# First experts' results stored by slot and summed in the linear attention, image by image

## The edit

The first experts' results are no longer scattered. Each slot tile is stored as it stands by a plain DMA from SyncE, and the slot numbers of every token are kept. `combine` is gone for them: in the linear attention GpSimd gathers each image's result rows by slot (four indirect DMAs an image: two tiles, two choices), VectorE adds them with their weights to T and takes mean and variance of the two tiles, and ScalarE makes the reciprocal deviation (logarithm, then exponential) and the shift, one to four images ahead of the projections. The norm of all tokens at the start of the linear attention is gone. The weight split moves into the first experts, one piece in every four slot tiles, with the low part on VectorE in place of GpSimd. In both experts the indirect DMAs take their rows straight from the routing's tables, with GpSimd's loop written out, and VectorE's copies of the rows are gone.

```diff
--- before.py
+++ after.py
+def written_out(stages, items):
+    lags = [lag for lag, _ in stages]
+    for s in range(min(lags), items + max(lags)):
+        for lag, body in stages:
+            if 0 <= s - lag < items:
+                body(Step(0, s - lag, 4), s == lag, s - lag == items - 1)
...
+        self.by_slot = not self.split
+        if self.by_slot:
+            self.slots = k.sb(f"{tag}_slots", [P, self.TOP, TILES], U32)
+        rows = self.SLOT_TILES * P if self.by_slot else TOK * self.TOP
...
-    def load(self, sp):
-        sp.sem_inc(self.low_ready, 2)
-        def body(at, first, last):
-            sp.wait_ge(self.low_ready, at.n + 1)
-            sp.dma_start(self.raw[:, at.b, :], self.piece(self.dram, at)).then_inc(self.loaded[at.b], 16)
-        pipeline(sp, [(0, body)], N, 2)
+    def piece(self, w, j):
+        return w[:, j // 2, (j % 2) * self.moe.F:(j % 2 + 1) * self.moe.F]
+    def load(self, sp, j):
+        if j >= 2:
+            sp.wait_ge(self.low_ready, j - 1)
+        sp.dma_start(self.raw[:, j % 2, :], self.piece(self.dram, j)).then_inc(self.loaded[j % 2], 16)
     def high(self, act):
         def body(at, first, last):
-            act.wait_ge(self.loaded[at.b], 16 * (at.round + 1))
-            self.nc.scalar.activation(self.piece(self.moe.w_high, at), self.raw[:, at.b, :],
-                                      ACT.Copy).then_inc(self.high_ready, 1)
+            j = at.n // self.EVERY
+            if at.n % self.EVERY == 0 and j < self.pieces:
+                act.wait_ge(self.loaded[j % 2], 16 * (j // 2 + 1))
+                self.nc.scalar.activation(self.piece(self.moe.w_high, j), self.raw[:, j % 2, :],
+                                          ACT.Copy).then_inc(self.high_ready, 1)
         return body
-    def low(self, pool):
+    def low(self, dve):
         def body(at, first, last):
-            pool.wait_ge(self.high_ready, at.n + 1)
-            self.nc.gpsimd.tensor_tensor(self.piece(self.moe.w_low, at), self.raw[:, at.b, :],
-                                         self.piece(self.moe.w_high, at), ALU.subtract).then_inc(self.low_ready, 1)
+            j = at.n // self.EVERY
+            if at.n % self.EVERY == 2 and j < self.pieces:
+                dve.wait_ge(self.high_ready, j + 1)
+                self.nc.vector.tensor_tensor(self.piece(self.moe.w_low, j), self.raw[:, j % 2, :],
+                                             self.piece(self.moe.w_high, j), ALU.subtract).then_inc(self.low_ready, 1)
         return body
...
 def linear_attention: gpsimd
-            pipeline(pool, [(0, add_output), (0, split.low(pool))], N, 2)
+            def gather(m, t):
+                if m >= 4 and t == 0:
+                    pool.wait_ge(ys_read, m - 3)
+                for c in range(moe.TOP):
+                    nc.gpsimd.indirect_dma_start(
+                        ys[:, m % 4, t, c, :], None, moe.y_dram,
+                        bass.IndirectOffsetOnAxis(ap=moe.slots[:, c, 2 * m + t:2 * m + t + 1],
+                                                  axis=0)).then_inc(ys_in[m % 4], 16)
+            def add_output(n):
+                pool.wait_ge(heads_ready, n + 3)
+                t = T[:, 2 * n:2 * n + 2, :]
+                nc.gpsimd.tensor_tensor(t, t, heads[:, n % 2], ALU.add).then_inc(tok_ready, 1)
+            for m in range(2):
+                for t in range(2):
+                    gather(m, t)
+            for m in range(N + 6):
+                if m + 2 < N:
+                    for t in range(2):
+                        gather(m + 2, t)
+                if m >= 6:
+                    add_output(m - 6)
 linear_attention: scalar
-            norm_on_scalar(act)
+            nc.scalar.preload_act_table_set("natural_log_exp_and_others")
...
+            def norm_factors(at, first, last):
+                act.wait_ge(var_ready, at.n + 1)
+                nc.scalar.activation(log_var[:], mean_var[:, at.b4, :, 1], ACT.Ln, bias=top.eps5[:]).then_inc(log_ready, 1)
+                act.wait_ge(log_ready, at.n + 1)
+                nc.scalar.activation(rstd[:, at.b4, :], log_var[:], ACT.Exp, scale=-0.5).then_inc(rstd_ready, 1)
+                act.wait_ge(rstd_ready, at.n + 1)
+                for t in range(2):
+                    ins = nc.scalar.activation(shift[:, at.b4, t:t + 1], neg_mean[:, at.b4, t:t + 1], ACT.Copy,
+                                               scale=rstd[:, at.b4, t:t + 1])
+                ins.then_inc(ln_ready, 1)
             def normed(at, first, last):
+                act.wait_ge(ln_ready, at.n + 1)
                 act.wait_ge(xT_ps, at.n + 1)
                 for t in range(2):
-                    tile = 2 * at.n + t
                     ins = nc.scalar.activation(
-                        xn[:, at.b, t, :], T[:, bass.ds(tile, 1), :].rearrange("p t c -> p (t c)"), ACT.Identity,
-                        bias=shift[:, bass.ds(tile, 1)], scale=top.ln_rstd[:, bass.ds(tile, 1)])
+                        xn[:, at.b, t, :], T[:, bass.ds(2 * at.n + t, 1), :].rearrange("p t c -> p (t c)"), ACT.Identity,
+                        bias=shift[:, at.b4, t:t + 1], scale=rstd[:, at.b4, t:t + 1])
                 ins.then_inc(xn_ready, 1)
...
-            pipeline(act, [(-2, normed), (-1, transposed), (0, parts), (1, split.high(act))], N, 2)
+            pipeline(act, [(-1, transposed), (-3, norm_factors), (-2, normed), (0, parts)], N, 4)
 linear_attention: vector
-            norm_on_vector(dve)
...
+            def moe_output(at, first, last):
+                of_tile = lambda t: T[:, bass.ds(2 * at.n + t, 1), :].rearrange("p t c -> p (t c)")
+                dve.wait_ge(ys_in[at.b4], 16 * 2 * moe.TOP * (at.round + 1))
+                for c in range(moe.TOP):
+                    for t in range(2):
+                        ins = nc.vector.scalar_tensor_tensor(
+                            of_tile(t), ys[:, at.b4, t, c, :], moe.weight[:, c, bass.ds(2 * at.n + t, 1)], of_tile(t),
+                            ALU.mult, ALU.add)
+                    ins.then_inc((first_added, ys_read)[c], 1)
+                    dve.wait_ge((first_added, ys_read)[c], at.n + 1)
+                for t in range(2):
+                    ins = nc.vector.bn_stats(stats[:, t, :], of_tile(t))
+                ins.then_inc(stats_ready, 1)
+                dve.wait_ge(stats_ready, at.n + 1)
+                if at.reuses:
+                    dve.wait_ge(ln_ready, (at + -4).n + 1)
+                for t in range(2):
+                    ins = nc.vector.bn_aggr(mean_var[:, at.b4, t, :], stats[:, t, :])
+                ins.then_inc(aggregated, 1)
+                dve.wait_ge(aggregated, at.n + 1)
+                nc.vector.tensor_scalar(neg_mean[:, at.b4, :], mean_var[:, at.b4, :, 0], -1.0, None,
+                                        ALU.mult).then_inc(var_ready, 1)
...
-            pipeline(dve, [(2, normalise), (0, features), (1, sums), (3, statistics)], N, 2)
+            pipeline(dve, [(-4, moe_output), (2, normalise), (0, features), (1, sums), (3, statistics)], N, 4)
 route
+            if moe.by_slot:
+                nc.vector.tensor_copy(moe.slots[:], slot[:])
...
 experts: gpsimd
-            def gather(at, first, last):
-                wait_apart(pool, xg_ps, at.n + 1, passed)
-                wait_apart(pool, from_ready, at.n + 1, passed)
+            def gather(n):
+                pool.wait_ge(xg_ps, n + 1)
                 nc.gpsimd.indirect_dma_start(
-                    xg[:, at.b4, :], None, moe.xn_dram,
-                    bass.IndirectOffsetOnAxis(ap=from_row[:, at.b4, :], axis=0)).then_inc(gathered[at.b4], 16)
-            def scatter(at, first, last):
-                wait_apart(pool, to_ready, at.n + 1, passed)
-                wait_apart(pool, y_ready, at.n + 3, passed)
+                    xg[:, n % 4, :], None, moe.xn_dram,
+                    bass.IndirectOffsetOnAxis(ap=moe.gather[:, n:n + 1], axis=0)).then_inc(gathered[n % 4], 16)
+            def scatter(n):
+                pool.wait_ge(y_ready, n + 3)
                 nc.gpsimd.indirect_dma_start(
-                    moe.y_dram, bass.IndirectOffsetOnAxis(ap=to_row[:, at.b4, :], axis=0),
-                    y[:, at.b4, :], None, bounds_check=TOK * moe.TOP - 1,
-                    oob_is_err=False).then_inc(scattered[at.b4], 16)
-            pipeline(pool, [(-3, gather), (2, scatter)], SLOT_TILES)
+                    moe.y_dram, bass.IndirectOffsetOnAxis(ap=moe.scatter[:, n:n + 1], axis=0),
+                    y[:, n % 4, :], None, bounds_check=TOK * moe.TOP - 1,
+                    oob_is_err=False).then_inc(scattered[n % 4], 16)
+            for step in range(-3, SLOT_TILES + 2):
+                if step + 3 < SLOT_TILES:
+                    gather(step + 3)
+                if step >= 2 and not moe.by_slot:
+                    scatter(step - 2)
             for b in range(4):
                 pool.wait_ge(scattered[b], 16 * ((SLOT_TILES - b + 3) // 4))
+        if moe.by_slot:
```

(99 more changed lines are left out.)

## The program it belongs to

```python
def _ln_t(v, eps=1e-05):
    m = jnp.mean(v, axis=-1, keepdims=True)
    s = jnp.var(v, axis=-1, keepdims=True)
    return (v - m) / jnp.sqrt(s + eps)
...
x = x + _L0_conv_ref(_gn(x), ...)
x = x + _L1_conv_ref(_gn(x))
t = _to_tokens(x)                        # 16 images x 256 tokens x 128 channels
t = t + _L2_attn_ref(_ln_t(t), ...)      # softmax attention
t = t + _L2_ffn_ref(_ln_t(t), ...)       # first experts: 8 experts, top 2, hidden 256
t = t + _L3_attn_ref(_ln_t(t), ...)      # linear attention (elu + 1), per image
t = t + _L3_ffn_ref(_ln_t(t), ...)       # second experts: 8 experts, top 2, hidden 512
x = _from_tokens(t, x)
```

## Where the time went without the edit

| | |
|---|---|
| time, median of 3 | 988.92 us |
| the profiled execution, its span | 994.43 us, 992.7 us |
| busy over the span: TensorE, VectorE, ScalarE, GpSimd | 77%, 53%, 48%, 48% |
| first experts (first to last result copy) | 395.5 to 575.3 us |
| `combine` of the first experts (first add to last add) | 586.1 to 605 us |
| linear attention, norm of the tokens (first to last) | 608.8 to 664.5 us |
| second experts, about | 720 to 970 us |

### Profiler output for the unedited kernel

How to read it: one execution, slowest core, us unless ns; L and a number is a source line. 1 busy time by engine, 2 the same in 40 slices (tenths; PEclk the granted TensorE clock), 3 DMA queues, 4 the chain that set the end, 5 groups by cost and what they waited for, 6 DMA issues and landing times. The chain is left out here.

```text
span 992.7 us, 20241 instructions
## 1 busy us (share of the span) xinstructions
PE 769.0 (77%) x4782; PEld 566.1 (57%) x4783; DVE 521.2 (53%) x1689; ACT 474.6 (48%) x1149; POOL 480.4 (48%) x507
## 2 busy tenths in 40 slices
PE   3796969899898838888888713777389999999970
PEld 1575946666665626444444402665268888888860
DVE  6587935776764475333333245566664333333436
ACT  2894426677774324343433344873144444444424
POOL 5000456667661002777777732443015666666744
PEclk9899877999996756999999965997559999999995
DMA  2001000000000410111111140123101111111117
GB/s 95 1 0 21 1 1 2 1 0 0 0 2 1 164 49 16 46 50 48 49 50 50 43 175 29 54 70 122 74 11 34 42 41 42 42 43 39 45 23 254
DMA packets 24312, 45.39 MB, mean 46 GB/s; under 512 B 7316, under 2 KB 12892, under 8 KB 23889
## 3 DMA queue, kind: packets, MB, share of 16 engines
q1 hardware_dynamic: 15184, 27.20, 8.0%
q0 software_dynamic: 9088, 17.72, 6.2%
HBM read 30.21 MB, written 15.60 MB: 46 GB/s over the span
## 5 line engine op out<-in xcount | busy, mean ns | idle before, releaser
L1056 DVE TENSOR_REDUCE negmax<-ps 128x2 f32<-128x512 f32 x128 | 82.5, 688 | 60.6 <-PE ps L892 59.7
L1731 POOL DMA_INDIRECT f_xg<-f_normed,f_from_row x71 | 69.2, 975 | 83.9 <-DVE f_from_row L1855 61.6
L1731 POOL DMA_INDIRECT d_xg<-d_normed,d_from_row x71 | 69.3, 976 | 79.9 <-DVE d_from_row L1855 58.5
L1815 ACT ACTIVATE f_silu<-ps 128x512 f32<-128x512 f32 x71 | 42.4, 598 | 127.1 <-PE ps L1783 127.1
L1738 POOL DMA_INDIRECT f_results<-f_y,f_to_row x71 | 71.9, 1012 | 57.4 <-issue 29.9
L799 ACT ACTIVATE prob<-ps 128x512 f32<-128x512 f32 x128 | 69.6, 598 | 44.4 <-PE ps L911 44.4
L1849 DVE TENSOR_TENSOR f_xgT_low<-ps,f_xgT 128x128 fp32r<-128x128 f32 x71 | 20.7, 292 | 133.4 <-ACT f_xgT L1819 133.4
L1738 POOL DMA_INDIRECT d_results<-d_y,d_to_row x71 | 71.8, 1011 | 26.3 <-issue 20.9
L1777 PE MATMUL ps<-d_w_in,d_xgT 128*128 x142 | 77.7, 629 | 3.7 <-ACT d_xgT L1819 1.5
L1798 PE MATMUL ps<-f_w_out,f_hT 128*128 x568 | 75.2, 275 | 0.6 <-DVE f_y L1843 0.6
L1798 PEld LDWEIGHTS ps<-f_w_out,f_hT 128*128 128x128 f32 x568 | 69.0, 192 | 1.0 <-issue 0.8
(11 more groups left out here) (359 smaller groups left out, 2064.2 us busy)
## 6 DMA issues: line engine op xcount, KB each, us to landing
d_ys<-d_results SPq DMA_DIRECT2D x8, 512.0 KB, 6.6
raw_weights<-in_f_in SPq DMA_DIRECT2D x16, 256.0 KB, 2.8
f_ys<-f_results SPq DMA_DIRECT2D x8, 512.0 KB, 7.3
X<-in_x SPq DMA_DIRECT2D x4, 512.0 KB, 5.7
d_normed<-X SPq DMA_DIRECT2D x8, 256.0 KB, 2.2
d_w_in<-in_d_in SPq DMA_DIRECT2D x1, 2048.0 KB, 7.9
f_normed<-X SPq DMA_DIRECT2D x8, 256.0 KB, 2.0
f_w_out<-in_f_out SPq DMA_DIRECT2D x1, 2048.0 KB, 7.7
```

The source lines that it names most:

```text
L1056: nc.vector.tensor_reduce(negmax[:, :, h // HG, col:col + 1], ps[:, 2 + h % 2, :].rearrange("p (t k) -> p t k", t=2), AX_X, ALU.max, negat ...
L1731: nc.gpsimd.indirect_dma_start(xg[:, at.b4, :], None, moe.xn_dram, bass.IndirectOffsetOnAxis(ap=from_row[:, at.b4, :], axis=0)).then_inc(g ...
L1815: nc.scalar.activation(silu[:, at.b, :], GATE(at.b), ACT.Silu).then_inc(silu_ready, 1)
```

## A guess before measuring

GpSimd was taken to bound the first experts before the change and TensorE after it. About 25 us gained there, less 15 us given back in the linear attention, made about 10 us off: 979 us, range 965 to 996 us.

## Measured

Change in run time: -3.0%.

The changed kernel takes 957.03 us in the median of 4 executions (954.41 to 963.99), 0.970 of the time before (95% interval 0.966 to 0.974): faster by some 32 us. The kernel before stands at 989.21 us with a fourth execution. Two of the seven executions of the kernel before that ran beside the experiments were in a slower state at a lower clock, and the ratios leave those two out. The forecast was 979 us, between 965 and 996 us.

A forecast was written before the change was run, and what follows sets the result against it.

The forecast's parts named there:

- GpSimd sets the pace of the first experts, TensorE will after the change: First experts: GpSimd's 2.59 us a slot tile falls to about 1.3 us without the scatter, so TensorE becomes the bound.
- The tile will take 2.2 to 2.25 us, so about 25 us are gained: First experts: TensorE, 34.91 us busy in 40, sets the tile; 0.35 us less on 71 tiles, about 25 us.
- The weight pieces, now in every fourth tile, fit into idle time: First experts: pieces of about 0.65 us on ScalarE and on VectorE in every fourth tile fit into idle time there.
- The linear attention gives 15 us back: Last result of the first experts to end of linear attention: about 114 us against 99, 15 us longer.
- the sum had 114: Linear attention: 6 us to first gather, 24 to fifth image's rows, 12 images at 5.5, 4 at 3.6, tail 4.
- The image's period: Linear attention: rises from 3.8 to about 5.5 us, with GpSimd at 4.9 to 5.6 and VectorE at 5.2 to 5.5.
- Routing and the second experts don't change by more than a microsecond or two: Routing and second experts: bound by TensorE, so they should change by no more than a microsecond or two.
- The way to the other side, 996 us: Linear attention: gathers keep 1.3 us, TensorE loses full clock, image 6.8 us, some 32 us growth; slower by over 1%: 0.20.

## Looking back

### Why the prediction was right in direction and wrong in size

The main cause of the gain is that GpSimd no longer issues the first experts' scatter. In the profiled executions of the two kernels the first experts got 41.9 us shorter and the stretch behind them, with the linear attention, 20.1 us longer. With the scatter alone put back into the changed kernel, a slot tile (128 result rows of one expert) took 2.54 us in place of 1.96 and the kernel 998.3 us in place of 957.0. The written-out loops without the row copies, put alone into the kernel before, left the tile at 2.54 us (2.57 before) and gained nothing.

- *GpSimd sets the pace of the first experts, TensorE will after the change.* Right. Before, GpSimd was full with a gather of 0.97 us, a scatter of 1.01 us and 0.3 us of issue before each. Afterwards it waits about 1 us a tile for TensorE, which is busy 39.2 us of 40.

- *The tile will take 2.2 to 2.25 us, so about 25 us are gained.* This is the step that failed. The tile takes 1.96 us, and the stage shrank by 42 us, 17 us more than forecast. TensorE's busy time of 34.91 us in 40, over 15.6 tiles, is 2.24 us a tile; it was read as TensorE's work. With the scatter put back it read 2.16 us again for the same products, against 1.92 us in the changed kernel, where TensorE hardly waits. So the busy share of a TensorE that stops in every tile overstates its work. Two parts of the difference can be read off the rows, the first two of before, the others of after:

```profile
500.40 0.33 PE L1770 MATMUL ps<-ident,d_xg 128*128 128x128 f32 x1 [0.47 <-DMA d_xg<-d_normed,d_from_row]
500.64 0.43 PE L1791 MATMUL ps<-ident,d_h 128*128 128x128 f32 x2
...
459.27 1.12 PE L1859 MATMUL ps<-d_w_in,d_xgT 128*128 x2
460.23 0.27 PE L1852 MATMUL ps<-ident,d_xg 128*128 128x128 f32 x1
460.34 0.38 PE L1873 MATMUL ps<-ident,d_h 128*128 128x128 f32 x2
```

  Behind a stop the first transposes stood 0.24 us apart in place of 0.11. And where TensorE doesn't stop, the next product starts 0.16 us before the recorded end of the last one (460.23 against 460.39 us); before a stop that tail counts in full. The Trainium skill warns of this measure on its page "Perfetto Trace Analysis", section "Identifying the Most-Contended Engine", for another reason: matmul busy time is a bad measure of TensorE's headroom because pipelined instructions look smaller in the trace, and the busy share of the weight loads is one to use in its place. The traces agree that the loads are the steadier measure: they took 1.16 us a tile before (18.02 us in 40) and 1.19 us after. But they show only that the work is the same, and not the pace: with TensorE at its limit they filled 24.25 of 40 us, 61%.

  The pace itself stood in the trace of before, at the start of the stage, before the scatters came into the way. These are TensorE's transposes of the gathered rows in the timeline of the kernel before:

```profile
392.63 0.27 PE L1770 MATMUL ps<-ident,d_xg 128*128 128x128 f32 x1
394.48 0.27 PE L1770 MATMUL ps<-ident,d_xg 128*128 128x128 f32 x1
396.33 0.27 PE L1770 MATMUL ps<-ident,d_xg 128*128 128x128 f32 x1
398.18 0.27 PE L1770 MATMUL ps<-ident,d_xg 128*128 128x128 f32 x1
```

  They follow each other at 1.85 us, and from 394 to 400 us TensorE had no idle time, so this is its own pace. The first scatter starts at 396.7 us, the gather behind it comes later, and from the next tile on a tile takes 2.57 us. At 1.85 to 1.96 us the term of the sum would have been 43 to 50 us. Why the tile goes from 1.85 us in the first steps to 1.96 us in the changed kernel is not shown.

- *The weight pieces, now in every fourth tile, fit into idle time.* Nearly: a tile behind a piece took 2.10 us in place of 1.96, some 2 us in all.

- *The linear attention gives 15 us back.* Right in kind, a little low: from the last result copy to the second routing's first store it is 129.1 us against 109.0, 20 us. From the last result store to the end of the attention's last add it is 119.5 us (521.2 to 640.7), where the sum had 114; before, from the last scatter, it is 102.3 us (576.7 to 679.0), where the prediction took 99. That is 17 us of the 20. Some 4 us more lie behind the last add, and the sum had no term for them: in the changed kernel no engine does anything from 641.2 to 646.2 us; before, that gap was 0.3 us (680.2 to 680.6). Its cause is open.

  The image's period was forecast at 5.5 us and is 5.63 us, but the reason for it was half wrong. It was put down to GpSimd and VectorE alike. GpSimd alone sets it: four gathers at 1.25 us and an add. When half the gathers were left out, the period fell to 4.32 us with all of VectorE's work still there, so VectorE needs no more than that and not 5.2 to 5.5 us. GpSimd's 1.25 us stood above the 1.0 to 1.2 us assumed (with the add these give 4.7 to 5.5 us, where the prediction wrote 4.9 to 5.6), because the 0.3 us of issue before each indirect DMA stays in a written-out loop. The first gather started 10.4 us behind the last store (521.2 to 531.6), where 6 us were allowed.

- *Routing and the second experts don't change by more than a microsecond or two.* From the second experts' first gather to the end both take 255.3 us. The two routings were 5.1 and 5.4 us shorter in the profiled execution, nearly all of it a granted clock near 1.00 in place of 0.70 in the same products, and the code ahead of the first routing, which is the same, was 7.4 us shorter (325.6 against 333.0 us). Neither needs the change: the kernel before with only the loops of the experts written out, whose code is unchanged up to there, took 327.8 us to the first routing and 47.7 us in it, against 48.0 us with all of the change. So the change itself accounts for about 22 us (42 less 20), where the prediction had 10 (25 less 15), and the rest of the measured 32 us is not shown to come from it. The fastest executions on record of the two kernels, 978.0 (of 11) and 954.4 us (of 4), lie 23.6 us apart, which fits these 22. Whether the change makes that clock likelier is open: with the scatter put back, the loops written out alone, and half the gathers left out, the first routing had 1.00, 1.00 and 0.71 and the second 0.71, 0.59 and 0.82.

- *The way to the other side, 996 us: the gathers keep their 1.3 us, and TensorE loses its full clock in the attention, so that an image takes 6.8 us.* Half of it came: the gathers did keep 1.25 us. TensorE's clock in the attention's middle was 0.84, below the 1.00 of the second half of that stage before; but TensorE was busy only 32 of 56 us there, and GpSimd, which set the pace, waited for nobody there, so the clock cost nothing.

### What to carry to other kernels

Where another engine holds TensorE up, don't take its busy share as the pace it would keep alone; look for a stretch where the other engine isn't in the way yet, such as the first tiles of a pipeline (1.85 us a tile here, where the busy time said 2.24). Count an indirect DMA at its issue as well as its busy time: what it costs GpSimd is the distance from start to start (1.25 us for a gather here), and moving rows from scatter to gather moves that cost to the next stage rather than removing it (64 gathers there for the 71 scatters here). A plain store of the tile as it stands took the cost off the stage where it set the pace.

### What the runs showed of the hardware that was not expected

The 0.30 us before each indirect DMA on GpSimd was the same in a loop with register waits and row copies, in a written-out loop without them, and for gathers as for scatters; directly behind an add it was 0.16 us. The transfer goes on behind the instruction: a gather's 0.94 us on GpSimd ends long before its rows land, 2.4 to 2.8 us from issue in the linear attention of the changed kernel. The Trainium skill's page "Perfetto Trace Analysis", section "DMA Instruction — SWDGE (GPSIMD)", says that such an instruction's profiled end is that of making the descriptors and not of the transfer, and the two numbers agree with it.
